# Cross attention and a routed FFN: the experts' weights broadcast by DMA, half of the query moves issued by GpSimd

## The diff under test

The tokens' weights are no longer split in two parts and spread by TensorE. TensorE turns them, ScalarE copies them to `wT` [8 x 512], SyncE's queue stores them in a scratch tensor in DRAM, and a DMA for each expert loads its row into all 128 partitions of one of two `wb` buffers: SyncE's queue for experts 0 and 1, ScalarE's for the others. The multiplication by the weights stands two slots later relative to the expert (one slot later for expert 1), GpSimd's additions follow it by one slot. The matrix `pick` and its building are gone. From group 2 on, the second half of the query moves (8 of 16) is issued by GpSimd in four slots. The scores start in slot 1 in place of slot 0 of each three, the value projection stands in slot 14 in place of 13, the first norm in slot 9 in place of 10, and the output's turn one slot later.

```diff
 
     TURN_C, K_OUT, K_MOVE = 2, 5, 11
-    NORM1, XN1, V_OUT, TURN_X, Q_OUT, V_MOVE = 10, 12, 13, 15, 17, 19
+    NORM1, XN1, V_OUT, TURN_X, Q_OUT, V_MOVE = 9, 12, 14, 15, 17, 19
     AHEAD = [(0, 0), (0, NORM1), (0, TURN_C), (0, XN1), (0, K_OUT), (0, TURN_X), (0, K_MOVE), (0, Q_OUT), (0, Q_OUT + 1),
              (1, NORM1), (1, XN1), (0, V_OUT), (0, V_MOVE), (1, TURN_C), (1, K_OUT), (1, TURN_X), (1, Q_OUT)]
     BESIDE_FIRST = (K_MOVE, V_OUT, Q_OUT + 1, V_MOVE)
-    SCORE_EVERY = 3
+    Q_POOL = (19, 20, 22, 24)
+    SCORE_EVERY, SCORE_AT = 3, 1
     EXP = SCORE_EVERY * PAIRS
     NORM2, TURN_X2, ROUTE = 18, 22, 24
     POWERS = (25, 26, 27, 29)
-    W_TURN, OUT = 2, EXP
+    W_TURN, OUT, TURN_OUT = 2, EXP, EXP + 1
 
...
-        pick = sb("pick", [P, E, P], F32R)
-        wT = sb("wT", [P, TOK], F32R)
+        wT = sb("wT", [E, TOK])
+        w_dram = nc.dram_tensor("w_dram", [2, E, TOK], F32).ap()
-        w_round = sb("w_round", [P, PAIRS, E], F32R)
-        w_split = sb("w_split", [P, PAIRS, 2, E])
-        wb = sb("wb", [P, TOK])
+        wb = sb("wb", [P, 2, TOK])
-        pick_ready = sem("pick_ready")
-        round_done = sem("round_done")
-        wb_made = sem("wb_made")
-        wb_ready = sem("wb_ready")
+        w_stored = sem("w_stored")
+        wb_loaded = [sem(f"wb_loaded_{k}") for k in (0, 1)]
...
 
-        def spread(eng, s, rows_of, placed):
-
-            for b in range(2):
-                for part in range(PARTS):
+        def spread(eng, s, rows_of, placed, parts=range(PARTS)):
+
+            for part in parts:
+                for b in range(2):
                     row = 2 * PARTS * DH * s + PARTS * DH * b + DH * part
                     to, src = rows_of(s, b, part, slice(row, row + DH))
                     eng.dma_start(f32(to), f32(src[J * DH * s:J * DH * (s + 1), b, :, :])).then_inc(placed, 16)
 
         def q_moves(n):
 
-            return (S * n - min(n, 2)) * SPREAD
+            return n * SPREAD
...
                     spread(sp, 0, q_rows_of, q_placed)
-                    if begun(g, 2):
-                        spread(sp, 1, q_rows_of, q_placed)
                     if 0 < g < G - 1:
...
 
+            def spread_weight(g, odd, e):
+
+                if begun(g):
+                    sp.wait_ge(prod_ready, E * g + e - 1)
+                sp.dma_start(wb[:, e % 2, :], w_dram[odd, e:e + 1, :].broadcast_to([P, TOK])).then_inc(wb_loaded[e % 2], 16)
+
             def experts(g, odd, slot):
+                if slot == W_TURN + 2:
+                    sp.wait_ge(wT_ready, g + 1)
+                    sp.dma_start(w_dram[odd], wT[:]).then_inc(w_stored, 16)
+
+                    sp.wait_ge(w_stored, 16 * (g + 1))
+                    spread_weight(g, odd, 0)
+                    spread_weight(g, odd, 1)
...
                     pool.wait_ge(v_zeroed, 1 + 2 * PAIRS)
-
-                    sel = raw_pick().rearrange("p (e m) -> p e m", e=E)
-                    nc.gpsimd.memset(sel, 0.0).then_inc(pool_const, 1)
-                    pool.wait_ge(pool_const, 6)
-                    nc.gpsimd.affine_select(out=sel, in_=sel, compare_op=ALU.not_equal, fill=1.0, base=0,
-                                            pattern=[[-1, E], [0, P]], channel_multiplier=1).then_inc(pool_const, 1)
-                    pool.wait_ge(pool_const, 7)
-                    nc.gpsimd.affine_select(out=sel, in_=sel, compare_op=ALU.not_equal, fill=1.0, base=-E,
-                                            pattern=[[-1, E], [0, P]], channel_multiplier=1).then_inc(pool_const, 1)
                 if g == 0 and slot == Q_OUT + 1 or g == 1 and slot == K_MOVE:
 
...
+
+                    part = Q_POOL.index(slot)
+                    if part == 0:
+                        pool.wait_ge(scores_ready, PAIRS * g)
+                        pool.wait_ge(q_hi_ready, g + 1)
+                        pool.wait_ge(q_lo_ready, g + 1)
+                    spread(nc.gpsimd, 1, q_rows_of, q_placed_by_pool, (part,))
 
             def back(g, odd, slot, beside):
...
             def experts(g, odd, slot):
-                if slot in (0, CH) and begun(g):
+                if slot in (2, CH + 2) and begun(g):
                     add(g - 1, E - 2 + slot // CH)
-                if slot % CH == 0 and slot // CH >= 3:
+                if slot % CH == 2 and slot // CH >= 3:
                     add(g, slot // CH - 2)
                 if slot in POOL_LOW:
                     high_done(pool, g, slot)
...
 
-            def spread_weight(g, e):
-
-                act.wait_ge(wb_made, E * g + e + 1)
-                if e or begun(g):
-
-                    act.wait_ge(prod_ready, E * g + e)
-                nc.scalar.copy(wb[:], p_y[:, (e + 1) % 2, :]).then_inc(wb_ready, 1)
+            def spread_weight(g, odd, e):
+
+                act.wait_ge(prod_ready, E * g + e - 1)
+                act.dma_start(wb[:, e % 2, :], w_dram[odd, e:e + 1, :].broadcast_to([P, TOK])).then_inc(wb_loaded[e % 2], 16)
 
             def experts(g, odd, slot):
-                if slot % CH == 2:
-                    if slot > CH:
-                        spread_weight(g, slot // CH - 1)
-                    elif begun(g):
-                        spread_weight(g - 1, E - 1)
+                if slot % CH == 3 and slot // CH >= 2:
+                    spread_weight(g, odd, slot // CH)
                 if slot == W_TURN + 1:
 
+                    if begun(g):
+                        act.wait_ge(w_stored, 16 * g)
                     act.wait_ge(wT_turned, g + 1)
-                    nc.scalar.copy(wT[0:2 * E, :], p_m[0:2 * E, :]).then_inc(wT_ready, 1)
+                    nc.scalar.copy(wT[:], p_m[0:E, :]).then_inc(wT_ready, 1)
                 act.wait_ge(up_done, U * g + slot + 1)
...
-                spread_weight(g - 1, E - 1)
+                pass
 
             by_group(act, front, back, experts, drain)
...
                         dve.wait_ge(q_placed, q_moves(g))
-                    if begun(g) and not begun(g, 3):
+                    if begun(g):
                         dve.wait_ge(q_placed_by_pool, SPREAD * g)
...
-                if slot < EXP and slot % SCORE_EVERY < 2:
+                if slot < EXP and slot % SCORE_EVERY >= SCORE_AT:
                     r = slot // SCORE_EVERY
                     sc = pair_bank(g, r)[:].rearrange("p s (j k) -> p (s j) k", k=SEQ)
-                    if slot % SCORE_EVERY == 0:
+                    if slot % SCORE_EVERY == SCORE_AT:
                         dve.wait_ge(scores_ready, PAIRS * g + r + 1)
...
-                                            ALU.mult).then_inc(route_step, 1)
-                    dve.wait_ge(route_step, 6 * g + 6)
-                    nc.vector.tensor_copy(w_round[:], w_norm[:]).then_inc(round_done, 1)
-                    dve.wait_ge(round_done, g + 1)
-                    nc.vector.tensor_copy(w_split[:, :, 0, :], f32(w_round[:]))
-                    nc.vector.tensor_tensor(w_split[:, :, 1, :], w_norm[:], f32(w_round[:]), ALU.subtract).then_inc(weights_ready, 1)
+                                            ALU.mult).then_inc(weights_ready, 1)
 
             def weigh(g, e):
 
                 dve.wait_ge(down_done, U * g + CH * (e + 1))
-                dve.wait_ge(wb_ready, E * g + e + 1)
+                dve.wait_ge(wb_loaded[e % 2], 16 * (E // 2 * g + e // 2 + 1))
                 if e >= 2:
 
                     dve.wait_ge(acc_ready, (E - 1) * g + max(e - 2, 1))
                 elif begun(g):
 
                     dve.wait_ge(acc_ready, (E - 1) * g)
-                nc.vector.tensor_tensor(prod[:, e % 2, :], p_y[:, e % 2, :], wb[:], ALU.mult).then_inc(prod_ready, 1)
+                nc.vector.tensor_tensor(prod[:, e % 2, :], p_y[:, e % 2, :], wb[:, e % 2, :], ALU.mult).then_inc(prod_ready, 1)
 
             def residual(g, odd):
                 dve.wait_ge(out_turned, g + 1)
@@ -878,11 +870,13 @@
 
             def experts(g, odd, slot):
                 first = not begun(g)
-                if slot % CH == 3:
-                    if slot > CH:
-                        weigh(g, slot // CH - 1)
+                if slot == EXP:
+                    weigh(g, 1)
+                elif slot % CH == 1 and slot != EXP + 1:
+                    if slot > 2 * CH:
+                        weigh(g, slot // CH - 2)
                     elif not first:
-                        weigh(g - 1, E - 1)
+                        weigh(g - 1, E - 2 + slot // CH)
                 dve.wait_ge(h_full_ready, U * g + slot + 1)
...
             def drain(g):
+                weigh(g - 1, E - 2)
                 weigh(g - 1, E - 1)
                 residual(g - 1, 1)
 
...
                         pe.wait_ge(q_placed, q_moves(g + 1))
-                        if not begun(g, 2):
-                            pe.wait_ge(q_placed_by_pool, SPREAD * (g + 1))
+                        pe.wait_ge(q_placed_by_pool, SPREAD * (g + 1))
...
-                if c == 0 and (e or begun(g)):
-
```

(60 more changed lines are left out.)

## The program it belongs to

```python
# x, ctx: [128, 64, 128]; Wq, Wk, Wv: [128, 128]; router_w: [128, 8]; up_w: [8, 128, 512]; down_w: [8, 512, 128]
def attention(q, k, v, Wq, Wk, Wv):          # 16 heads of 8
    qp, kp, vp = relu(q @ Wq.T), relu(k @ Wk.T), relu(v @ Wv.T)
    E = 8 ** -0.5 * einsum('bqhd,bkhd->bhqk', heads(qp), heads(kp))
    return einsum('bhqk,bkhd->bqhd', softmax(E), heads(vp))

def ffn(x, router_w, up_w, down_w):          # 8 experts, hidden 512, top 4
    w = softmax(x @ router_w)
    w, idx = top_k(w, 4); w = w / sum(w)
    h = gelu_tanh(einsum('bsd,edh->bseh', x, up_w))
    y = einsum('bseh,ehd->bsed', h, down_w)
    return sum(w[..., None] * take_along_axis(y, idx), axis=2)

x = x + attention(layernorm(x), ctx, ctx, Wq, Wk, Wv)
x = x + ffn(layernorm(x), router_w, up_w, down_w)
```

## Where the time went without the edit

| | before |
|---|---|
| time, median of 3 runs (lowest to highest) | 1176.73 us (1174.95 to 1182.11) |
| profiled execution: its time, and its span | 1173.81 us, 1172.0 us |
| busy: TensorE, VectorE, ScalarE, GpSimd | 1104.0, 956.3, 688.3, 708.2 us |
| ScalarE's copies of the spread weights, one | 0.59 us |
| load of `c_in`, 256 KB, from issue to landing | 9.1 us |
| query moves issued by GpSimd (low part), to landing | 10.3 us |
| TensorE's waits for query rows (`q_lo`), total | 4.2 us in 8 waits |

### Its profile

One profiled execution on the slowest core, in us unless ns is written; L12 is line 12 of the kernel. 1 busy time (PEld: TensorE's weight loads), 2 busy tenths in 40 slices (PEclk: granted clock), 3 DMA queues, 4 the chain that ended last, 5 costly groups with the idle time before them and its releaser, 6 DMA issues.

```text
span 1172.0 us, 18687 instructions
## 1 busy us (share of the span) xinstructions
PE 1104.0 (94%) x5987; PEld 918.7 (78%) x5987; DVE 956.3 (82%) x1937; ACT 688.3 (59%) x1110; POOL 708.2 (60%) x567
## 2 busy tenths in 40 slices
PE   3569999999999999999999999999999999999997
PEld 2557888788888878888887888888788888878875
DVE  5568788888878898888889888888888888887876
ACT  2235556665656666565666656656665665666564
POOL 5155474756747476674747657484665748566684
PEclk9978999999999999999999999999999999999999
DMA  8761343636133263514427352342734244250000
GB/s 158 121 88 25 37 39 53 57 46 58 28 49 40 51 59 46 58 26 49 42 48 61 46 47 36 47 44 47 63 43 44 39 49 46 46 46 10 1 10 10
DMA packets 131199, 55.96 MB, mean 48 GB/s; under 512 B 84384, under 2 KB 129824, under 8 KB 131104
## 3 DMA queue, kind: packets, MB, share of 16 engines
q1 hardware_dynamic: 129760, 53.18, 38.1%
q0 software_dynamic: 768, 1.07, 0.9%
q10 hardware_dynamic: 576, 0.52, 0.4%
HBM read 12.78 MB, written 4.19 MB: 14 GB/s over the span
## 4 chain that ended last, share of the span: by engine, by line
PE 58%; DVE 17%; SPq 8%; DMA 8%; issue 7%; POOL 1%; ACT 1%; ACTq 0%; DVEq 0%; POOLq 0%
SPq L336 8%; PE p_m L1034 8%; PE p_u L915 6%; DMA q_rows<-q_lo 6%; PE p_y L915 6%; PE p_u L917 6%; PE p_u L916 6%; PE p_y L917 6%; PE p_y L916 6%; PE p_s L997 4%; PE p_s L1013 4%; DVE probs L777 2%; DVE h_hi L891 2%; DVE xn L684 2%; DVE prod L869 2%
## 5 line engine op out<-in xcount | busy, mean ns | idle before, releaser
L525 POOL TENSOR_TENSOR h_lo<-h_full,h_hi 128x512 fp32r<-128x512 f32 x256 | 344.6, 1352 | 269.0 <-DVE h_hi L891 245.1
L613 ACT ACTIVATE h_full<-p_u 128x512 f32<-128x512 f32 x512 | 306.9, 599 | 330.2 <-PE p_u L917 320.9
L894 DVE TENSOR_TENSOR h_lo<-h_full,h_hi 128x512 fp32r<-128x512 f32 x256 | 242.2, 952 | 42.1 <-ACT h_hi L618 38.0
L915 PE MATMUL p_u<-x_hi,up_hi 128*128 128x512 f32 x512 | 217.6, 425 | 0.0
L915 PE MATMUL p_y<-h_hi,dn_hi 128*128 128x512 f32 x512 | 205.5, 401 | 2.7 <-DVE h_lo L894 1.0
L917 PE MATMUL p_u<-x_hi,up_lo 128*128 128x512 f32 x512 | 202.7, 396 | 0.0
L916 PE MATMUL p_u<-x_lo,up_hi 128*128 128x512 f32 x512 | 202.0, 395 | 0.0
L917 PE MATMUL p_y<-h_hi,dn_lo 128*128 128x512 f32 x512 | 202.0, 394 | 0.0
L916 PE MATMUL p_y<-h_lo,dn_hi 128*128 128x512 f32 x512 | 201.3, 393 | 0.0
L891 DVE CAST h_hi<-h_full 128x512 fp32r<-128x512 f32 x272 | 133.0, 493 | 22.0 <-ACT h_full L613 19.7
L618 ACT ACTIVATE h_hi<-p_u 128x512 fp32r<-128x512 f32 x240 | 143.2, 597 | 0.0
(11 more groups left out here) (147 smaller groups left out, 1610.4 us busy)
## 6 DMA issues: line engine op xcount, KB each, us to landing
k_rows<-k_hi SPq DMA_DIRECT2D x124, 64.0 KB
k_rows<-k_lo SPq DMA_DIRECT2D x124, 64.0 KB
q_rows<-q_hi SPq DMA_DIRECT2D x120, 64.0 KB
q_rows<-q_lo SPq DMA_DIRECT2D x120, 64.0 KB
x_in<-in_x_dram SPq DMA_DIRECT2D x16, 256.0 KB, 9.1
c_in<-in_ctx_dram SPq DMA_DIRECT2D x16, 256.0 KB, 9.1
v_rows<-v_sb SPq DMA_DIRECT2D x64, 64.0 KB, 5.6
out_dram<-c_in SPq DMA_DIRECT2D x16, 256.0 KB, 5.8
```

The costliest lines, as they stand in the source:

```text
L525: nc.gpsimd.tensor_tensor(h_lo[:, slot % NH, :], h_full[:, slot % NH, :], f32(h_hi[:, slot % NH, :]), ALU.subtract).then_inc(h_lo_pool, 1)
L613: nc.scalar.activation(h_full[:, slot % NH, :], p_u[:, slot % 2, :], ACT.Gelu_apprx_tanh).then_inc(h_full_ready, 1)
L894: nc.vector.tensor_tensor(h_lo[:, slot % NH, :], h_full[:, slot % NH, :], f32(h_hi[:, slot % NH, :]), ALU.subtract).then_inc(h_lo_dve, 1)
L915: nc.tensor.matmul(out, lhs_hi, rhs_hi, start=start, stop=False)
```

## Forecast, written ahead of the run

TensorE's instruction stream was taken as the bound: 1176.7 us, minus 29.4 for spread matmuls, minus 2 for start and tail, plus 4 for friction, minus 4 for query-row waits, gave 1145 us, range 1135 to 1160.

## Timing with the edit

New time over old: 1.0501, so slower.

The changed kernel takes 1236.43 us (1228.92 to 1237.26, 5 runs) against 1175.95 us, now also the median of 5: ratio 1.0501, interval 1.0466 to 1.0537. The profiled execution has a span of 1227.0 us in place of 1172.0; it is the fastest of the five, so the spans differ by 55.0 us and the medians by 60.5.

What follows compares the result with a forecast made beforehand.

Steps and rivals of the forecast that it cites:

- TensorE's stream as the bound: Steady state: TensorE's instruction stream bounds, busy 69.07 us of 70; work removed there leaves the time unless new waits appear.
- 29.4 us of it removed: TensorE's stream, all 16 groups: dropping 128 matmuls that spread the experts' weights, 0.23 us each, saves 29.4 us.
- about 4 us of new friction: Whole kernel: an allowance of 4 us added to the sum for new friction.
- a spread matmul costs 0.23 us of its stream: TensorE: a matmul lasts 0.39 us, but overlapping the next it costs 0.23 us of the stream.
- The weights arrived in time: Weight broadcasts: a 256 KB load lands in 9.1 us; some 12 us given, 10 us for experts 0 and 1.
- GpSimd gets 8 issues a group at about 0.75 us each, in slots where it still fits: GpSimd's query moves: the issues add 6 us a group to its 44.23 us busy time, and fit.
- The strongest rival named in it: GpSimd's issues or transfers come late; 14 groups wait 3 us each, 42 us, about 1187 us; no chance of its own.
- the 4.2 us that the scores waited for query rows should go: TensorE's scores: their waits for query rows vanish, saving 4.2 us, taken as 4 in the sum.
- A gain of some 2 us for both ends: Start and tail: no selection matrix to build, one broadcast and one copy fewer, estimated at 2 us for both.

## Looking back

### Why the prediction was wrong

The forecast was 1145 us, in a range of 1135 to 1160; the kernel took 1236.4 us, against 1175.95 before. The forecast had TensorE's stream as the bound, 29.4 us of it removed, and about 4 us of new friction.

**The main cause.** Query moves issued by GpSimd stop that engine for 5 to 11 us once in 31 moves. In the changed kernel it stopped four times (10.9, 10.4, 9.5 and 6.2 us), each time in front of work that TensorE soon needs, and the four groups took 312.2 us in place of 273.8: 38.4 of the 55.0 us by which the two profiled spans differ. The start (9.0 us) and the other groups (7.8 us) make up the rest. With GpSimd issuing 4 moves a group in place of 8 there were two stops, and the kernel took 1194.8 us in place of 1236.4; the two missing stops are about half of that. With these moves alone put into the kernel before, four stops came too, and it took 1242.4 us, 5.7% more. There the other groups lost 1.8 us each as well, and VectorE was slower in the slots with GpSimd's issues: one of its low parts took some 3.15 us in place of 0.69 in 12 of the groups.

**What was right.** TensorE was the bound, and a spread matmul costs 0.23 us of its stream. But no run shows the whole gain: the shortest median distance of undisturbed groups was 67.8 us (with 4 moves by GpSimd), 0.9 us less than before and not 1.84. The weights arrived in time nearly always: VectorE waited for a broadcast 1.1 us in all. An issue by GpSimd lasts 0.78 us (high part) or 0.89 us (low part) in the median, close to the 0.75 of the forecast.

**The step that failed: "GpSimd gets 8 issues a group at about 0.75 us each, in slots where it still fits".** The price was read from 16 issues, 8 for each of the first two groups. The cost that counts appears first at the 32nd, which the kernel before never reaches, so no row of before showed it. It could be asked, though, what such an engine does when many of its transfers are outstanding or done; the forecast took a per-instruction price for the whole price. The strongest rival named in it, issues or transfers coming late, had the right engine and a wrong form: 3 us in each of 14 groups, 1187 us in all, where there were four stops of 6 to 11 us.

**The second step that failed: "the 4.2 us that the scores waited for query rows should go", and 4 us for all friction.** Those waits rose to 20.6 us. They were small before not because the moves had slack but because they landed just as TensorE asked, 23.7 us after the first of them was issued. The sum asked whether the new broadcasts would land in time themselves and had no term for what they do to the moves beside them, only 4 us for all friction: 25.2 MB on ScalarE's queue, through the same DMA engines. The time given to the moves did not shrink; with all of them back on SyncE's queue TensorE asks 24.7 us after the first issue, and they land later. That run, which has no stops, waited 47.0 us for query rows and took 1228.5 us; with the broadcasts of experts 2 to 7 cut from 256 to 16 KB as well (120 of 128 partitions left out), 20.7 us and 1186.6 us. From the first issue to the scores it took 28.3 us with full broadcasts, 26.4 with small ones and 23.9 before: 1.9 us come from the size of the broadcasts, and the other 2.5 us are open between the new order of the moves, the shifted slots and the store and broadcasts that stay on SyncE's queue. So undoing the part with the main cause uncovers the second one, and neither alone explains the missing gain. The Trainium skill, DMA: Bandwidth & Descriptors, in the section SWDGE vs HWDGE vs iDMA under "Issuing engines are not separate DMA queues", says that DMAs run on the same 16 engines and interleave whichever engine starts them; the 42 us that the smaller broadcasts on another queue gave back agree.

**The start.** A gain of some 2 us for both ends was forecast; the first group's weights came 9.0 us later. From the first scores to these weights it took 56.2 us in place of 47.2. With the value projection back in slot 13 (on top of the moves) it took 53.7 us, so that shift accounts for 2.5 us. The other 6.5 us go with TensorE's pace: its matmuls run at half pace until 104 us, where in the kernel before the eight turnings at 61.8 us took 1.07 us in place of 1.95 and the trace's clock record shows the upper level from 60.2 to 70.4 us. Why it did not rise there with the new slots was not found.

**Left open.** Low parts by GpSimd come up to 1.0 us late about twice a group in every kernel with the new slots, 13.1 us in all even where GpSimd issues no moves in the steady state, against 0.5 us before. Nearly half of them follow directly behind GpSimd's `rstd`, a step of the first norm that now stands one slot earlier, and half behind GpSimd's own wait for VectorE; which of the shifted slots does it was not tried.

### What to carry to other kernels

Before a transfer is given more time pressure, by a shorter loop or by more bytes beside it, read when it lands against when it is asked for: a wait of a few tenths of a microsecond in a profile is not slack. A price per issue read from a handful of DMAs on GpSimd says nothing about the thirty-second; run as many as the kernel will issue, and put no work that the critical engine needs soon behind them. And when two parts of a change lean on each other, as here the moves by GpSimd relieve the queue that the broadcasts load, test both halves and a mixture: 4 moves in place of 8 took 1194.8 us against the changed kernel's 1236.4.

### What was not expected of the hardware

- GpSimd stops for 5.4 to 10.9 us once in 31 moves of 64 KB (ahead of the 32nd, 63rd, 94th and 125th), with full, small and no broadcasts. Each move leaves 48 packets in the trace, and in all 14 stops of four kernels the engine goes on only after the last packet of all moves issued so far has ended, 1.3 to 3.5 us after it (in the first stop of the changed kernel at 235.49 us, the last packet at 233.3 us). So a stop lasted as long as the moves under way still needed. The Trainium skill, DMA: Bandwidth & Descriptors, section SWDGE vs HWDGE vs iDMA, says that for its DMAs GpSimd's software writes descriptors into rings in SBUF. A ring that fills and has to be emptied would fit the constant count and the end of the stops; that is argued, and whether count, bytes or descriptors decide was not tried, as all moves are alike.
- An issue on SyncE's queue lasts 0.65 us at the start of a run of 16 moves and about 1.7 us at its end with broadcasts beside them (1.1 us before). That the issues slow down because the DMA engines are behind would fit, and is not shown.
- VectorE was slower where GpSimd issues moves: with GpSimd's moves alone added to the kernel before, a low part on VectorE took up to 3.18 us in place of 0.69 in 12 groups. GpSimd's own low part and addition run in the same microseconds; which of them does it was not separated.
- A wait of 3.8 to 4.2 us costs TensorE more than itself: the matmuls behind it start 0.43 us apart in place of 0.23 for some microseconds, with a granted clock of 0.50.
